# The log-decay rows of a chunked scan built on the chip instead of by transfers

### What does this kernel compute?

```python
xn = _layernorm(x)
# scan branch
xn2 = xn * rsqrt(mean(xn * xn) + EPS) * norm_w
proj = xn2 @ in_proj_w.T                       # z, x_ssm, B, C, dt
x_conv = _silu(causal_conv(x_ssm, conv_w, K=4) + conv_b)
dt = softplus(dt_raw + dt_bias)
dA = exp(-exp(A_log) * dt)
h = h * dA_t + dtx_t * B_t                     # step over 2048 tokens
y_t = einsum('bhpn,bhn->bhp', h, C_t)
s = xn + ((y + D * x_heads) * _silu(z)) @ out_proj_w.T
# expert branch
one_hot = one_hot(argmax(xn @ Wg + bg))
ffn = sum over experts of one_hot * (gelu(xn @ W1[e]) @ W2[e])
out = x + s * _silu(ffn)
```

### What does the change do?

The 15 rows put together by transfers are no longer there. c is computed on TensorE into the four quarters of the partitions: chunk n goes to partitions 32*(n % 4) onwards and column block n // 4, by 16 products with 32 output partitions from `decay_8` (each head's log decay four times negated and four times as it is). ScalarE and VectorE make the three bf16 pieces of that (`part`, `less`), and five VectorE operations with per-partition factors made of `ends` give `seg_l` and `seg_r`, with 32 rows per chunk. The products of the exponents take the quarter of the chunk (`own`), both of a pair first, then both mask products. The rank sums, gates, key reads and conv inputs are put in another order on TensorE and ScalarE. `ecum` comes in three parts, the last beside tile 5, and `late_k` in five of 256 KB, beside tiles 6 to 14, where one transfer of 1280 KB stood beside tile 5. The chunks whose inputs are prepared ahead are laid out somewhat differently over the steps. Left out below are declarations of semaphores and what only follows from them.

```diff
-AHEAD = [n + 2 for n in range(10)] + [13, 15] + [None] * 4
-SECOND = {9: 12, 10: 14}
+AHEAD = [2, None, 4, 5, 6, 7, 8, 9, 11, 12, 14] + [None] * 5
+SECOND = {0: 3, 7: 10, 9: 13, 10: 15}
 
 POOL_FROM = 10
 
 
 LATE = 11
 LATE_TOKENS = (NT - LATE) * P
-KEYS_AT = {3: 11, 6: 12, 9: 13, 10: 14, 12: 15}
+KEYS_AT = {3: 11, 6: 12, 8: 13, 9: 14, 10: 15}
+
+ROWS_AT = (6, 8, 10, 12, 14)
+
+QUAD = (0, 1, 4, 5)
...
-        decay = sb("decay", [P, 2, NT * NH])
-        cT = sb("cT", [P, P])
-        ecT = sb("ecT", [P, P])
-        pc = sb("pc", [P, 3, P], BF16)
-        rest = sb("rest", [P, 2, P])
-        minus = sb("minus", [R12, NH, P], BF16)
+        decay = sb("decay", [P, NT * NH])
+        decay_h = sb("decay_h", [P, NT * NH])
+        decay_8 = sb("decay_8", [P, NT * NH, 8])
+        ecT = sb("ecT", [NT * NH, P])
+
+
+        part = sb("part", [P, 2, NG * P], BF16)
+        less = sb("less", [P, NG * P])
+        ends = sb("ends", [P, 3, 2, NH, 4])
+        end_q = sb("end_q", [P, 3, 2, NH])
+        end_h = sb("end_h", [P, 2, NH])
+        end_s = sb("end_s", [P, 2])
+        later = sb("later", [P, 2])
+        seg_l = sb("seg_l", [P, NG * P], BF16)
+        seg_r = sb("seg_r", [P, NG, NH, P], BF16)
...
 
-
-            sp.wait_ge(minus_ready, 5)
-            sp.dma_start(seg_r[0:R12, :].rearrange("r (n k) -> r n k", n=NT),
-                         bc(minus[:].rearrange("r h t -> r (h t)").unsqueeze(1), [R12, NT, NH * P])).then_inc(minus_in, 16)
-
-
-            def pieces(q):
-                sp.dma_start(seg_l[NH * q:NH * (q + 1), :], pc[NT * NH:, q, :]).then_inc(pieces_in, 16)
-
-            sp.wait_ge(cT_done, 2)
-            pieces(0)
-            sp.wait_ge(pieces_done, 1)
-            pieces(1)
-            sp.wait_ge(pieces_done, 3)
-            pieces(2)
-
             def load_experts(j):
                 e = sp.value_load(te[0:1, j:j + 1], min_val=0, max_val=E - 1)
                 sp.dma_start(w1_t[:, j % 4, :], w1[bass.ds(e, 1), :, :].rearrange("e p n -> p (e n)"))\
...
                 load_experts(j)
             sp.wait_ge(ecT_done, 1)
-            sp.dma_start(ec_rows, ecT[NT * NH:, :]).then_inc(ec_stored, 16)
-            for j in range(2, 4):
-                load_experts(j)
-            sp.wait_ge(ec_stored, 16)
+            sp.dma_start(ec_rows, ecT[:]).then_inc(ec_stored, 16)
 
...
-            for n, at in enumerate((slice(0, GP), slice(GP, LATE * P))):
+
+            def rows_of(n):
+                at = slice(n * GP, min((n + 1) * GP, LATE * P))
                 for half in range(2):
                     sp.dma_start(ecum[half * HD:(half + 1) * HD, :, at],
                                  bc(ec_heads[half, :, at].unsqueeze(0), [HD, 2, at.stop - at.start])).then_inc(ecum_in[n], 16)
 
-            def late_rows():
-                sp.dma_start(late_k[:], bc(ec_rows.rearrange("(h n) t -> h (n t)", h=NH)[:, LATE * P:].unsqueeze(0),
-                                           [P, NH, LATE_TOKENS])).then_inc(late_in, 16)
+            def late_rows(k):
+                at = slice((LATE + k) * P, (LATE + k + 1) * P)
+                sp.dma_start(late_k[:, :, k * P:(k + 1) * P],
+                             bc(ec_rows.rearrange("(h n) t -> h (n t)", h=NH)[:, at].unsqueeze(0), [P, NH, P])).then_inc(late_in, 16)
+
+            load_experts(2)
+            sp.wait_ge(ec_stored, 16)
+            rows_of(0)
+            load_experts(3)
+            rows_of(1)
 
             for j in range(4, NJ):
                 sp.wait_ge(f_ps, j - 3)
                 load_experts(j)
                 if j == 5:
-                    late_rows()
+                    rows_of(2)
+                if j in ROWS_AT:
+                    late_rows(ROWS_AT.index(j))
 
             for k in range(4):
                 sp.wait_ge(scattered[k], 16 * ((NJ - k + 3) // 4))
...
             pe.wait_ge(wT_done, 1)
             mm(bank[3][:, 0:D], wT[:, 1, :], wT[:, 0, :], start=True, stop=True).then_inc(w_bc_ps, 1)
-            conv_inputs(0, 1, 7)
-            gates(0)
+            gates(1)
             pe.wait_ge(bf_ready, 2)
             pe.wait_ge(hot_done, 1)
             mm(bank[2][:, RANK:RANK + NT * E], before_bf[:], hot[:].rearrange("p t e -> p (t e)"), start=True, stop=True)
             mm(bank[2][:, RANK + NT * E:RANK + 2 * NT * E], ones_bf[:], hot[:].rearrange("p t e -> p (t e)"), start=True, stop=True)\
                 .then_inc(rank_ps, 1)
-            gates(1)
-
-            pe.wait_ge(sums_ready, 3)
-            pe.wait_ge(log_decay_done, 2)
-            pe.wait_ge(w_bc_done, 1)
-            mm(bank[3][:, 0:P], decay[:].rearrange("p a k -> p (a k)"), upto[:], start=True, stop=True)
-            mm(bank[3][:, P:P + NT * NH], after[:], decay[:, 0, :], start=True, stop=True)
-            mm(bank[3][:, P + NT * NH:2 * P], ones[:], decay[:, 0, :], start=True, stop=True).then_inc(cum_ps, 1)
             pe.wait_ge(z_done, 1)
             gates(2)
+            conv_inputs(0, 0, 6)
+
+            pe.wait_ge(sums_ready, 3)
+            pe.wait_ge(log_decay_done, 3)
+            pe.wait_ge(w_bc_done, 1)
+            mm(bank[3][0:NT * NH, 0:P], decay_h[:], upto[:], start=True, stop=True)
+            mm(bank[3][:, P:P + NT * NH], after[:], decay[:], start=True, stop=True)
+            mm(bank[3][:, P + NT * NH:2 * P], ones[:], decay[:], start=True, stop=True).then_inc(cum_ps, 1)
+
             pe.wait_ge(rank_used, 2)
-            read_keys(0)
+            for n in range(NT):
+                q, k = n % 4, n // 4
+                ins = mm(bank[2][32 * q:32 * (q + 1), k * P:(k + 1) * P], decay_8[:, n * NH:(n + 1) * NH, :].rearrange("p h k -> p (h k)"), upto[:],
+                         start=True, stop=True)
+            ins.then_inc(rows_ps, 1)
             pe.wait_ge(z_done, 2)
             gates(3)
-            pe.wait_ge(v_done, 1)
-            read_keys(1)
+            conv_inputs(0, 1, 7)
 
             def log_decays(k):
                 if k >= 2:
                     pe.wait_ge(L_done, k - 1)
                 for n in (2 * k, 2 * k + 1):
-                    mm(pairs[k % 2][:, n % 2, :], seg_l[:, n * P:(n + 1) * P], seg_r[:, n * NH * P:(n + 1) * NH * P],
-                       start=True, stop=False)
-                    ins = mm(pairs[k % 2][:, n % 2, :], ident_bf[:], never[:].rearrange("p h t -> p (h t)"), start=False, stop=True)
+                    q, at = n % 4, slice(n // 4 * P, (n // 4 + 1) * P)
+                    own = slice(32 * q, 32 * (q + 1))
+                    mm(bank[QUAD[q]], seg_l[own, at], seg_r[own, n // 4, :, :].rearrange("p h t -> p (h t)"), start=True, stop=False)
+                for n in (2 * k, 2 * k + 1):
+                    ins = mm(bank[QUAD[n % 4]], ident_bf[:], never[:].rearrange("p h t -> p (h t)"), start=False, stop=True)
                 ins.then_inc(seg_ps, 1)
...
@@ -573,13 +577,12 @@
                 if len(js) > 2:
                     tile(js[2], lambda: None)
 
+            pe.wait_ge(z_done, 4)
             pe.wait_ge(bf_ready, 5)
-            pe.wait_ge(minus_in, 16)
-            pe.wait_ge(z_done, 4)
-            keep_busy(3, 0)
-            pe.wait_ge(pieces_in, 16 * 3)
-            pe.wait_ge(pieces_r_in, 16 * 3)
+            pe.wait_ge(seg_done, NH + 1)
             log_decays(0)
+            read_keys(0)
+            log_decays(1)
 
             pe.wait_ge(cum_exp, 1)
             pe.wait_ge(inv_in, 3)
@@ -587,17 +590,22 @@
                 ins = mm(bank[3][:, 0:2 * NJ], hot_lo[:, t, :], tok_hi[:, t, :, :].rearrange("p a j -> p (a j)"),
                          start=(t == 0), stop=(t == NT - 1))
             ins.then_inc(inv_ps, 1)
-            log_decays(1)
-            for k in range(2, 4):
-                log_decays(k)
-                pe.wait_ge(v_done, k)
-                read_keys(k)
+            log_decays(2)
+            pe.wait_ge(v_done, 1)
+            read_keys(1)
+            log_decays(3)
             log_decays(4)
+            pe.wait_ge(v_done, 2)
+            read_keys(2)
+            pe.wait_ge(tap, 3)
+            conv_inputs(1, 0, 6)
             log_decays(5)
-            for h in range(2):
-                pe.wait_ge(tap, 3 * (h + 1))
-                conv_inputs(1, h, 6 + h)
-                log_decays(6 + h)
+            log_decays(6)
+            pe.wait_ge(v_done, 3)
+            read_keys(3)
+            log_decays(7)
+            pe.wait_ge(tap, 6)
+            conv_inputs(1, 1, 7)
             pe.wait_ge(L_done, 7)
             transpose_in(0)
...
 
-            act.wait_ge(small_const, 2)
-            last_tap(0, 0)
-            last_tap(0, 1)
             gates(0)
             gates(1)
             gates(2)
-            keys_to_sbuf(0)
+            act.wait_ge(small_const, 2)
+            last_tap(0, 0)
+            act.wait_ge(rows_ps, 1)
+            a(part[:, 0, :], bank[2], ACT.Copy).then_inc(part_done, 1)
+            act.wait_ge(less_done, 1)
+            a(part[:, 1, :], less[:], ACT.Copy).then_inc(part_done, 1)
+            last_tap(0, 1)
```

(123 more changed lines are left out.)

### Where does the old version spend its time?

One profiled execution on the slowest core, in us unless ns is written; L12 is line 12 of the kernel. 1 busy time (PEld: TensorE's weight loads), 2 busy tenths in 40 slices (PEclk: granted clock), 3 DMA queues, 4 the chain that ended last, 5 costly groups with the idle time before them and its releaser, 6 DMA issues.

```text
span 152.9 us, 3000 instructions
## 1 busy us (share of the span) xinstructions
PE 137.4 (90%) x958; PEld 102.9 (67%) x958; DVE 107.1 (70%) x311; ACT 80.4 (53%) x196; POOL 72.8 (48%) x98
## 2 busy tenths in 40 slices
PE   6999998999998995937999999999999999969980
PEld 2359644333237885916998798898898999858860
DVE  0786659996078862770736996949977687897973
ACT  3088484595899873241245625637455545665100
POOL 7977993405702275560274736556473724423000
PEclk9999689999999999998799999999999999999999
DMA  3913004376894087997085848375556540028044
GB/s 112 349 12 41 0 0 177 123 244 196 235 253 101 0 237 238 150 297 286 15 248 154 204 135 265 130 233 167 179 163 183 167 161 39 19 67 229 0 137 137
DMA packets 16983, 23.25 MB, mean 152 GB/s; under 512 B 2232, under 2 KB 8936, under 8 KB 16968
## 3 DMA queue, kind: packets, MB, share of 16 engines
q1 hardware_dynamic: 13016, 17.90, 39.5%
q0 software_dynamic: 1840, 4.12, 9.6%
q10 hardware_dynamic: 2112, 1.05, 2.4%
HBM read 19.13 MB, written 3.64 MB: 149 GB/s over the span
## 4 chain that ended last, share of the span: by engine, by line
PE 68%; DVE 12%; DMA 9%; issue 4%; ACT 3%; another core or an unknown queue 2%; SPq 1%; DVEq 0%; ACTq 0%
PE bank L451 12%; PE pair_a L442 12%; DMA w_t<-w 6%; PE bank L358 5%; PE pair_b L482 3%; PE bank L499 3%; DMA xs<-x 3%; PE pair_b L538 2%; PE pair_b L391 2%; PE pair_a L391 2%; PE bank L495 2%; PE pair_b L471 2%; PE pair_b L428 2%; PE pair_b L430 2%; DVE L L1131 2%
## 5 line engine op out<-in xcount | busy, mean ns | idle before, releaser
L856 POOL DMA_INDIRECT f_rows<-f_t,tok_out x23 | 23.1, 1006 | 39.1 <-ACT f_t L713 36.4
L851 POOL DMA_INDIRECT xg<-xn_rows,tok_in x23 | 23.0, 1001 | 18.0 <-DVE tok_out L1117 6.7
L442 PE MATMUL pair_a<-xgT,w_t 128*128 128x128 f32 x184 | 25.1, 279 | 6.2 <-DMA w_t<-w 3.6
L442 PEld LDWEIGHTS pair_a<-xgT,w_t 128*128 128x128 f32 x184 | 22.7, 191 | 10.6 <-issue 5.1
L706 ACT ACTIVATE hT<-pair_a 128x512 f32<-128x512 f32 x23 | 13.7, 596 | 24.4 <-PE pair_a L442 18.1
L451 PE MATMUL bank<-w_t,hT 128*128 128x128 f32 x184 | 26.3, 288 | 0.0
L451 PEld LDWEIGHTS bank<-w_t,hT 128*128 128x128 f32 x184 | 23.2, 197 | 2.1 <-issue 2.0
L1102 DVE SCALAR_TENSOR_TENSOR cv<-bank,half_w,cv 128x384 f32<-128x384 f32 (+3 forms) x30 | 19.3, 643 | 4.2 <-ACT cv L663 2.4
L696 ACT ACTIVATE x_w<-x_dt,sm 128x64 f32<-128x64 f32 x60 | 15.8, 343 | 0.0
L1131 DVE TENSOR_TENSOR L<-L,pair_b 128x512 f32<-128x512 f32 x15 | 10.3, 684 | 6.2 <-PE pair_b L471 6.1
L702 ACT ACTIVATE xgT<-pair_a 128x128 f32<-128x128 f32 x23 | 6.3, 277 | 13.6 <-PE pair_a L436 13.2
(11 more groups left out here) (207 smaller groups left out, 269.0 us busy)
## 6 DMA issues: line engine op xcount, KB each, us to landing
w_t<-w SPq DMA_DIRECT2D x46, 256.0 KB
late_k<-ec_rows SPq DMA_DIRECT2D x1, 1280.0 KB
xn_rows<-xn POOLq DMA_DIRECT2D x1, 1024.0 KB, 5.5
out<-xn SPq DMA_DIRECT2D x4, 256.0 KB, 2.2
ecum<-ec_rows SPq DMA_DIRECT2D x2, 448.0 KB
xs<-x SPq DMA_DIRECT2D x2, 256.0 KB, 3.9
xs<-x ACTq DMA_DIRECT2D x2, 256.0 KB, 4.3
ecum<-ec_rows SPq DMA_DIRECT2D x2, 256.0 KB, 6.6
```

What stands on the lines that cost most here:

```text
L442: ins = mm(bank[j % 2][:, h * P:(h + 1) * P], w1_t[:, j % 4, h * P:(h + 1) * P], xgT[:, j % 3, :], start=True, stop=True)
L851: g.indirect_dma_start(xg[:, j % 4, :], None, xn_rows, bass.IndirectOffsetOnAxis(tok_in[:, j:j + 1], 0))\
L856: g.indirect_dma_start(f_rows, bass.IndirectOffsetOnAxis(tok_out[:, j:j + 1], 0), f_t[:, j % 4, :], None)\
```

### How long did it take before?

| | before |
|---|---|
| time, median of 3 runs | 155.3 us (155.25 to 155.9) |
| the profiled execution's own time | 154.57 us |
| its span | 152.9 us |
| PE (TensorE matmul) busy | 137.4 us, 90% |
| DVE (VectorE) busy | 107.1 us, 70% |
| ACT (ScalarE) busy | 80.4 us, 53% |
| POOL (GpSimd) busy | 72.8 us, 48% |
| chain that ended last, by engine | PE 68%, DVE 12%, DMA 9%, issue 4%, ACT 3% |

### Faster or slower?

The edit cost 5.0% of the run time.

The kernel became slower: 163.92 us median (161.91 to 167.3, 10 runs) against 155.97 us (153.96 to 157.35, 10 runs) of the kernel before on the same chips, a ratio of 1.0497 with a 95% interval of 1.0434 to 1.0559. The profiled execution took 162.98 us, with a span of 161.1 us against 152.9 before.

What follows compares the result with a forecast made beforehand. Bounds taken: the decay matrices (TensorE busy 14.63 of 15 us, ScalarE 12.32) and a 3.6 us wait for expert weights with the low clock behind it. 155.3 - 4.5 + 2 = 152.8 us, range 150.2 to 155.6.

Steps and rivals of the forecast that it cites:

- The gain from tile 6's weights: At tile 6: 384 KB replace 1280 KB queued ahead, weights come about 3.7 us sooner; 4.5 us counted with the clock.
- the low clock behind it: After the wait for tile 6's weights: the clock's fall to 0.83 for 10 us should go, worth 1.7 us.
- The price of the decay stage: Decay matrices: on-chip chain ends near 33 us, 1 to 2 us later; 2 us charged in all.
- the two exponent products of a pair overlapped as hoped: Decay matrices: if a pair's two products overlap in their own quarters, TensorE no longer limits; no separate size.
- the key copies: Decay stage: ScalarE takes two key copies more and becomes the limit; within the 2 us charged in all.
- the later one-hot pass: Decay stage: the 2.29 us one-hot pass moves behind the on-chip chain; within the 2 us charged in all.
- the three transfers of the kernel before: Before the decay matrices: three small transfers of 1.91 us together, which the on-chip chain replaces.
- The slow way that was named: Before the decay matrices: TensorE idles about 3 us, clock drops, weight wait moves; 157 us; slower by over 0.5%: 0.13.
- The weight wait only moves to another tile: Expert weights, part of the 157 us slow way: tile 6's 3.6 us wait moves to another tile instead of vanishing.

### Why was the prediction wrong?

The forecast was 152.8 us, 150.2 to 155.6, faster; the measured time was 163.92 us, slower.

**The main cause, which the sum didn't hold at all.** The change cuts one `late_k` transfer of 1280 KB (packets of 2560 bytes, all partitions reading the same 10 KB) into five of 256 KB (packets of 512 bytes, all partitions reading the same 2 KB). Each of the five takes 6.95 to 9.79 us from first packet to last, with DMA engines as low as 13% busy at 41 GB/s, and the weights queued behind them land 8.55 to 10.97 us after their issue. With each partition reading rows of its own (of the expert weights, so that the last chunks compute other values), at the same size, packet length and place, each takes 1.71 to 3.15 us and the kernel took 156.4 us, a ratio of 1.0005 instead of 1.0497. Cut by partitions from the same tensor, with the key products moved to later steps, it took 155.97 us, 0.9947. The form of these five transfers is therefore worth 1.049 to 1.055, some 7.7 to 8.6 us, the whole of the loss. The split alone, put into the kernel before, made that slower too: 161.08 us against 157.07, a ratio of 1.0159. The step of the prediction that failed is the one that priced these transfers by their bytes at 240 GB/s: it took 384 KB in place of 1280 KB ahead of tile 6 and gave the five later pieces, of the same total, no price. They cost more than all that the change could gain.

**The gain from tile 6's weights.** Forecast: the wait of 3.6 us and the low clock behind it would go, 4.5 us in all. The size held: with the transfer spread in a form that isn't slow, and the key products later, the kernel before took 150.9 us against 154.39, a ratio of 0.9733 (0.9647 to 0.982), 4.1 us. But only the wait is shown to have gone. The forecast counted up to 1.7 us for the clock, and in the profiled execution of that kernel it read 0.83 between 60 and 70 us all the same, although TensorE had no wait for weights; this execution took 152.3 us, and the four quickest took 150.21 to 150.9 us with a mean granted clock of 0.989 to 1.0 against its 0.974. So the nearness of 4.1 to 4.5 is in part luck. That run also had no 384 KB of `ecum` ahead of tile 6 as the change has. In the kernel after, TensorE is busy 8.78 us between 60 and 70 us where it had 6.36; the waits at later tiles give it back between 72 and 114 us.

**The price of the decay stage.** Forecast: the chain on the chip would end 1 to 2 us later than the transfers, near 33 us, and 2 us in all. The sixteen products with 32 outputs were cheap, and the two exponent products of a pair overlapped as hoped:

```profile
25.11 1.08 PE L419 MATMUL bank<-upto,decay 128*32 128x128 f32 x32
...
31.01 0.39 PE L432 MATMUL pair_a<-seg_r,seg_l 32*128 32x512 bf16 x2 [2.04 <-DVE seg_r L1095]
31.33 0.60 PE L434 MATMUL pair_a<-never,ident_bf 128*128 128x512 bf16 x2
31.77 1.82 PE L394 MATMUL bank<-xqT,w_bc 128*128 128x512 f32 x2
33.52 0.61 PE L432 MATMUL pair_b<-seg_r,seg_l 32*128 32x512 bf16 x2
34.06 1.03 PE L434 MATMUL pair_b<-never,ident_bf 128*128 128x512 bf16 x2
```

(Timeline of PE in the kernel after: start, length, engine, line, operation, and the idle time before it.) The start at 31.01 us is not to be set against 31.79 us in the kernel before: the clock of that trace read 0.58 between 16 and 20 us, where this one has 1.00. Two traces that both have the low clock there compare better: the kernel before, and the kernel after with the old order of the steps, both with the cut by partitions. Their first exponent product and the first product of the first expert tile, and the same two of the kernel after with one transfer of 1280 KB:

```profile
31.77 0.39 PE L431 MATMUL pair_a<-L,hT 15*128 15x512 bf16 x1
47.26 1.13 PE L445 MATMUL pair_a<-xgT,w_t 128*128 128x128 f32 x8 [0.71 <-ACT xgT L705]
...
32.48 0.39 PE L432 MATMUL pair_a<-seg_r,seg_l 32*128 32x512 bf16 x2 [2.04 <-DVE seg_r L1095]
49.73 1.06 PE L446 MATMUL pair_a<-xgT,w_t 128*128 128x128 f32 x8
...
30.76 0.39 PE L430 MATMUL pair_a<-seg_r,seg_l 32*128 32x512 bf16 x2 [2.04 <-DVE seg_r L1093]
47.96 1.13 PE L444 MATMUL pair_a<-xgT,w_t 128*128 128x128 f32 x8
```

The start comes 0.7 us later, close to the forecast, and the stage, from the one product to the other, takes 17.25 us instead of 15.49, 1.8 us more. The clock fell in it. One window of the kernel after (length, busy us by engine, PEclk, DMA share, GB/s):

```profile
33.00:35.00 2.00, 2.00 (x7) 0.45 (x7) 2.00 (x4) 0.35 (x1) 0.00 (x0) 0.50 0.14 22
```

TensorE had stood still 2.04 us for `seg_r`, and the granted clock read 0.50, the lower of its levels (1.2 GHz), between 33 and 35 us; a pair of mask products took 1.03 us there and 0.60 us elsewhere. But this is not the price. The kernel after with one transfer had the same standstill and kept its clock at 1.00, and its stage takes 17.20 us; the kernel after itself, with the low clock, takes 17.59. The waits of the kernel after from 31 to 50 us have this row (us in total, times, longest):

```profile
ACT L L695 <- PE pair_b L434: 4.2, 3, 1.8
```

ScalarE sat idle 4.2 us for the exponents of one pair of banks, against 0.9 before (2.3 with one transfer and the full clock). And the key copies, of which two formerly stood ahead of this stage, now alternate in the chain with the exponent passes on one bank: TensorE waits 1.7 us for them in 3 pieces, where the kernel before has no such wait. All of the change but the form of the transfers costs 1.022 (0.9947 over 0.9733), or 3.4 us where 2 were charged; the intervals leave 1.2 to 5.6 us, so the charge may have been right. It isn't the order of the steps, since with the old order put back beside the cut by partitions the kernel still took 155.3 us against 154.39. How it divides between the key copies and the later one-hot pass was not tested.

The forecast also read the three transfers of the kernel before as 1.91 us together. That is the time in which the SyncE queue issued them, and GpSimd issued three more in 1.86 us. The sum doesn't hang on it.

**The sum by what was measured**: 0.9733 for spreading, times 1.022 for the rest, times 1.055 for the form of the five transfers gives the measured 1.0497. This must come out, since the last two factors are quotients of measured ratios. A check that is not built in: the split put alone into the kernel before stands at 1.0159 / 0.9733 = 1.044 over the same kernel cut by partitions, near the 1.055. Without the slow form 0.8 us of gain would have been left, or none (0.984 to 1.0054).

**The slow way that was named.** TensorE stood still before the decay matrices, 2.04 us where 3 were named, and the clock fell there, but the stage with it was only some 0.4 us longer than without, and this is not what decided. "The weight wait only moves to another tile" was nearer: it moved to five tiles, though for another reason than the bytes, and 157 us was far too little.

### What carries over to other kernels?

When a broadcast from DRAM is cut into parts, cut it so that each part keeps the long pieces (by partitions here), or look at how few bytes all partitions then read together: the bytes and the packet count say nothing of it, and what stands behind it in the same queue pays, and loads on another queue too. DMA engines that are mostly idle while transfers are queued are the sign; bandwidth isn't what is short then. And when one of several changes is a relocation of transfers, price it for all the places it goes to, not only for the place it leaves.

### What did the runs show that was not expected?

- 256 KB in 512-byte packets took 6.95 to 9.79 us when all partitions read the same 2 KB and 1.71 to 3.15 us when each read its own rows, with 33 and 27 ns for a packet. What in the memory or the engines makes the gaps was not shown. A hint from the kernel after: the two `ecum` transfers of 192 KB beside tile 5, in 1536-byte packets, each with 64 partitions reading the same 3 KB of the same tensor, took 3.95 us together beside other traffic, with the DMA engines 98% busy between 60 and 62 us. A small shared source left no engine idle there, with pieces three times as long.
- With the slow transfers alone put into the kernel before, TensorE waited 5.8 us for gathered tokens, which another queue loads, and 2.0 us for the weights in the same queue; the kernel before waits 3.6 us for weights and never for gathered tokens.
- Two products of 32 rows each in different quarters of the partitions took 0.39 us together, as long as one of 15 rows alone in the kernel before. Thirty-two passes with 32 outputs took 1.08 us, 34 ns each.
- The same standstill of 2.04 us before the same products was followed by the half clock in the kernel after and by the full clock in the kernel after with one transfer of 1280 KB. In the kernel before with the transfer cut by partitions the clock fell between 60 and 65 us without a wait for weights; TensorE had been busy 1.29 and 0.70 us in the two stretches of 2 us before it.
